# Attention and experts block with adaptive normalization on 8 cores: three token blocks loaded as one transfer behind the key weights, their statistics moved between the key remainders

## The chip, the cores and the metric

The program runs on the 8 cores of one Trainium2 chip. Every core computes one of the 8 sequences (512 tokens of 128 channels) with the same weights; the cores exchange nothing. A time is the device time of the slowest core, in microseconds (us).

## The reference

For every sequence, with six modulation vectors drawn from its condition `c`:

```
mod = silu(c) @ wmod                       # sa, ca, ga, sb, cb, gb
h = layernorm(x) * (1 + ca) + sa
q, k, v = h @ wq.T, h @ wk.T, h @ wv.T     # 128 -> 1024 each, reshaped (not transposed) to 16 heads of 64
x = x + ga * (softmax(q k.T / 8) v) @ wo.T # over the 512 positions of each reshaped head
u = layernorm(x) * (1 + cb) + sb
x = x + gb * (u + 2 shared experts(u) + top 2 of 8 routed experts(u), weighted by their scores)
```

An expert is an RMS norm, 128 to 512, exact gelu, 512 to 128. `ga` and `gb` have their magnitudes lifted to at least 0.25. All is in fp32; the change touches only what lies before the first attention scores.

## The kernel before

The 512 tokens are four blocks ("quads") of 128. The program of each engine is written out by hand, in its own order, with semaphores between them; a block of code at the end of `program` gives each engine its list. After a head, of which all of this text speaks, a loop over 97 slots does the attention and the experts; the scores of tile 0 (`pe_score`, L309) are its first work.

The head, for block 0: SP loads the token block, the first 128 KB of the modulation weights, the key weights in two halves of 256 KB (`wk_loaded`), then wq, wv, the rest of the modulation weights, four small tables and wo (L797 to L809). ScalarE (ACT) loads `c` and, behind it on its own queue, token blocks 1 to 3, one transfer of 64 KB each (L882, L883), and then computes an exponential of `c`.

TensorE (PE) turns the identity matrix 16 times to be busy (L834), forms two modulation columns (L839), transposes the normalized block 0 (L842), turns the identity four more times (L845, `KEEP_WARM`), and computes the keys of block 0 in four groups (`pe_first_k`, L278), the first two from the first half of wk and the other two from the second, each of eight fp32 matmuls, which the trace shows as 16. Then come the queries of block 0 (L265), the transposes of the normalized blocks 1 to 3 (L852) and the slots.

Keys and queries are split into a rounded part and a remainder. ACT writes the rounded part of a key group (L519) and VectorE (DVE) the remainder (`dve_first_k`, L570). Numbered from 0, these are "remainder 0" to "remainder 3" below. In front of a block's normalization (L921) DVE takes its mean and variance (`statistics`: bn_stats L915, bn_aggr L916) and GpSimd (POOL) the reciprocal deviation `rstd` (L982, L983). The DVE program runs strictly in this order: statistics of block 0, silu of `c`, normalization of block 0, modulation columns, statistics 1, a broadcast of silu (`scB`), statistics 2, remainders 0 and 1, statistics 3, remainders 2 and 3, normalizations 1 to 3, and then four query remainders (L565), of which the second frees the first score matmul. Statistics q wait on the load of block q alone.

Of the kernel before, what the change touches and what calls it, by code (L numbers as in the profile page):

```python
# [21 lines left out]
P = 128  # L22
# [6 lines left out]
QUADS, GQ = SEQ // P, P // GT  # L29
# [59 lines left out]
def chain(eng, sem):  # L89

    seen = [0]

    def link(ins):
        seen[0] += 1
        ins.then_inc(sem, 1)
        eng.wait_ge(sem, seen[0])

    return link


def program(nc, dram):
    with ExitStack() as ctx:
        sem = lambda name: ctx.enter_context(nc.semaphore(name))
# [5 lines left out]
        x, hT, hTq = sb("x", [P, QUADS, C]), sb("hT", [P, QUADS, P]), sb("hTq", [P, QUADS, P])  # L109
# [39 lines left out]
        def part(n):  # L149

            return PT[:, n // IT, n % IT, :]
# [19 lines left out]

        c_loaded, small_loaded = sem("c_loaded"), sem("small_loaded")
        wmod_loaded = [sem("wmod_loaded%d" % i) for i in range(2)]
        x_loaded = [sem("x_loaded%d" % q) for q in range(QUADS)]
        wk_loaded = [sem("wk_loaded%d" % i) for i in range(2)]
        wq_loaded, hq_ready, wv_loaded, wo_loaded = sem("wq_loaded"), sem("hq_ready"), sem("wv_loaded"), sem("wo_loaded")
        expert_loaded = [sem("expert_loaded%d" % i) for i in range(RING_W)]
# [26 lines left out]
        def by_group(rows, bank):  # L204
            return bank[rows, :].rearrange("p (c g t) -> p c g t", c=4, g=GQ)

        def into_groups(buf, rows, par, half, odd):

            v = buf[rows, par, :, :].rearrange("p g (c o t) -> p o c g t", o=2, t=GT)
            return v[:, odd, 4 * half:4 * half + 4]  # L210
# [357 lines left out]
        def dve_first_k(dve, n):  # L568
            dve.wait_ge(part_hi, n + 1)
            dve.tensor_tensor(into_groups(KL, slice(0, P), 0, *divmod(n, 2)), by_group(slice(0, P), first_k[n]),  # L570
                              into_groups(KH, slice(0, P), 0, *divmod(n, 2)), ALU.subtract).then_inc(part_lo, 1)
# [224 lines left out]
        @block.sync  # L796
        def _(sp):  # L797
            xr = dram["x"].rearrange("(q p) c -> p q c", p=P)
            sp.dma_start(x[:, 0, :], xr[:, 0, :]).then_inc(x_loaded[0], 16)
            sp.dma_start(wmod[:, 0:2 * C], dram["wmod"][:, 0:2 * C]).then_inc(wmod_loaded[0], 16)  # L800
            for i in range(2):
                cols = slice(i * 4 * P, (i + 1) * 4 * P)
                sp.dma_start(wk[:, cols], dram["wkT"][:, cols]).then_inc(wk_loaded[i], 16)
            sp.dma_start(wq[:], dram["wqT"]).then_inc(wq_loaded, 16)
            sp.dma_start(wv[:], dram["wvT"]).then_inc(wv_loaded, 16)
            sp.dma_start(wmod[:, 2 * C:], dram["wmod"][:, 2 * C:]).then_inc(wmod_loaded[1], 16)
            for name, t in (("cent", cent), ("g2", g2), ("b1", b1), ("b2T", b2T)):
                sp.dma_start(t[:], dram[name]).then_inc(small_loaded, 16)
            sp.dma_start(wo[:], dram["woT"]).then_inc(wo_loaded, 16)  # L809
            sp.wait_ge(mod_done, 2)  # L810
            for e in range(E):
                if e >= RING_W:
                    sp.wait_ge(w_split, 2 * (e - RING_W + 1))
                load_expert(sp, e)
                if e in COPY_BEHIND:
                    copy_keys(sp, COPY_BEHIND.index(e) + 1)
            sp.wait_ge(gT_out, 1)
            sp.dma_start(gates, gT[0:E_R, :]).then_inc(gates_stored, 16)
            sp.wait_ge(gates_stored, 16)
            for s in range(1, SUMS):  # L820
                sp.dma_start(part(s), gates[s - 1, :].partition_broadcast(P)).then_inc(gate_loaded[(s - 1) // 4], 16)  # L821
            out = dram["out"].rearrange("(q p) c -> p q c", p=P)
            for i in range(2):
                half = slice(i * QUADS // 2, (i + 1) * QUADS // 2)
                sp.wait_ge(res_ready, i + 1)
                sp.dma_start(out[:, half, :], x[:, half, :]).then_inc(stored, 16)
            sp.wait_ge(stored, 32)
# [49 lines left out]
        @block.scalar  # L877
        def _(act):
            act.preload_act_table_set("exp_and_others")
            act.dma_start(cT[:], dram["cT"]).then_inc(c_loaded, 16)  # L880
            xr = dram["x"].rearrange("(q p) c -> p q c", p=P)
            for q in range(1, QUADS):  # L882
                act.dma_start(x[:, q, :], xr[:, q, :]).then_inc(x_loaded[q], 16)  # L883
            act.wait_ge(c_loaded, 16)
            act.activation(ec[:], cT[:], ACT.Exp, scale=-1.0).then_inc(exp_c, 1)
            act.wait_ge(modT_ready, 1)
            for q in range(QUADS):

                act.wait_ge(zT_done, min(q, 1) + 1)
                act.activation(hT[:, q, :], ps_z[:, q * P:(q + 1) * P], ACT.Identity, scale=modT[:, 1:2],  # L890
                               bias=modT[:, 0:1]).then_inc(h_ready, 1)
                if q == 0:
                    for n in range(4):
                        act_first_k(act, n)
                    for f in range(2, 4):
                        act_qk(act, 0, f)
            for k in range(LAST):
                act_slot(act, k)
                if k == MOD_AT:
                    act.wait_ge(mod_done, 1)  # L900
                    act.activation(mod[:].rearrange("p k c -> p (k c)"), ps_mod[:], ACT.Copy).then_inc(mod_out, 1)
                if k == MOD_AT + MOD_STEP:
                    act.wait_ge(mod_done, 2)
                    act.activation(modT[:, 2:3], ps_mod[:, 0:1], ACT.Copy).then_inc(mod_out, 1)
            for u in LATE_UNITS:
                act_unit(act, u)

        @block.vector
        def _(dve):
            link = chain(dve, dve_chain)  # L910

            def statistics(q):
                dve.wait_ge(x_loaded[q], 16)
                wait(dve, mv_ready, q)
                link(dve.bn_stats(stats[:], x[:, q, :]))  # L915
                dve.bn_aggr(mv[:, q, :], stats[:]).then_inc(mv_ready, 1)  # L916

            def normalized(q):
                dve.wait_ge(mv_ready, q + 1)
                dve.wait_ge(rstd_ready, q + 1)  # L920
                dve.tensor_scalar(hT[:, q, :], x[:, q, :], mv[:, q, 0:1], rstd[:, q:q + 1], ALU.subtract, ALU.mult  # L921
                                  ).then_inc(z_ready, 1)

            statistics(0)

            dve.wait_ge(exp_c, 1)
            link(dve.tensor_scalar(ec[:], ec[:], 1.0, None, ALU.add))
            link(dve.reciprocal(ec[:], ec[:]))
            dve.tensor_tensor(sc[:], ec[:], cT[:], ALU.mult).then_inc(silu_ready, 1)
            normalized(0)  # L930
            dve.wait_ge(modT_done, 1)
            dve.tensor_copy(modT[:, 0:1], ps_modT[:, 0:1])
            dve.tensor_scalar(modT[:, 1:2], ps_modT[:, 1:2], 1.0, None, ALU.add).then_inc(modT_ready, 1)
            statistics(1)
            dve.wait_ge(silu_ready, 1)
            dve.tensor_copy(scB[:], sc[:].to_broadcast([P, P])).then_inc(silu_ready, 1)
            statistics(2)
            dve_first_k(dve, 0)
            dve_first_k(dve, 1)
            statistics(3)  # L940
            dve_first_k(dve, 2)
            dve_first_k(dve, 3)
            for q in range(1, QUADS):
                normalized(q)
            for f in range(2, 4):
                for odd in range(2):
                    dve_qk(dve, 0, f, odd)
            for k in range(LAST):
                dve_slot(dve, link, k)
                if k in FIRST_V_AT:  # L950
                    for slot in range(2):
                        dve_v(dve, 0, 2 * FIRST_V_AT.index(k) + slot)
                if 0 <= k - MOD_AT - MOD_STEP - 1 < 8:
                    dve_mod(dve, link, k - MOD_AT - MOD_STEP - 1)
                if k == MOD_AT + 12:
                    dve.wait_ge(small_loaded, 64)
                    link(dve.tensor_copy(centH[:], cent[:]))
                    dve.tensor_tensor(centL[:], cent[:], centH[:], ALU.subtract).then_inc(cent_ready, 1)
                    dve.tensor_tensor(b2s[:], b2T[:, 0:1], b2T[:, 1:2], ALU.add)
            for u in LATE_UNITS:  # L960
                dve_unit(dve, u)
            dve_back(dve, 0)
            dve_back(dve, 1)
# [69 lines left out]
```

## Time and profile before

| | us |
|---|---|
| median of 3 runs | 209.89 |
| lowest, highest | 209.39, 210.46 |
| the profiled execution | 209.19 |
| its span, core 6, the slowest | 207.5 |
| spans of the 8 cores | 203.3 to 207.5 |
| PE busy, of that span | 197.6 (95%) |
| ACT, DVE, POOL busy | 163.7, 156.3, 126.7 |

The span runs from the first to the last instruction of a core; the time of the execution lies around it. The busy time of PE is an average over the whole span. In the first slices it is lower, where PE waits for loads and for the other engines, and a matmul's duration depends on the clock that TensorE has at that moment.

### The profile page before, as it was taken

To read this page: it belongs to the slowest core of one execution; us is meant where nothing else is said; L and a number is where in the kernel's file an instruction comes from. 1 tells how busy PE (TensorE), PEld (TensorE's weight loads), DVE (VectorE), ACT (ScalarE), POOL (GpSimd) and SP (SyncE) were. 2 spreads that over 40 slices of the span, in tenths; PEclk is the share of its full clock that TensorE was granted. 3 is DMA by queue.
4 is the path that set the end of the run, shared out by engine and by line. 5 is a ranking of instruction groups with operands and counts; after the bars stand their busy time and mean duration, and the time that the engine had idled before them with its cause. 6 is when DMAs were issued, how large, how long until landed. Compare 5 with 4: busy or idle time off the path is not lost.

```text
span 207.5 us, 4457 instructions; the slowest of 8 cores (203.3 to 207.5 us)
## 1 busy us (share of the span) xinstructions
PE 197.6 (95%) x1484; PEld 158.5 (76%) x1484; DVE 156.3 (75%) x390; ACT 163.7 (79%) x398; POOL 126.7 (61%) x177
## 2 busy tenths in 40 slices
PE   6897999999999999999999999999998999999993
PEld 6795567677687687578677677877988999988792
DVE  1349899999777669887789775746898866699882
ACT  2047789989899679799678987985897999998770
POOL 1412344899998786799778997469188000689400
PEclk9999999999999999999999999999999999999999
DMA  4860059618543124433002031000000008600001
GB/s 67 282 190 0 2 96 193 120 11 194 107 99 103 32 69 103 113 94 104 0 10 91 3 77 29 3 0 3 0 0 0 5 9 219 182 0 2 3 0 52
DMA packets 14023, 13.84 MB, mean 67 GB/s; under 512 B 1576, under 2 KB 10920, under 8 KB 14000
## 3 DMA queue, kind: packets, MB, share of 16 engines
q1 hardware_dynamic: 13424, 13.35, 26.4%
q8 instruction: 12, 0.20, 0.5%
q10 hardware_dynamic: 576, 0.20, 0.4%
q14 instruction: 11, 0.09, 0.2%
HBM read 10.12 MB, written 0.28 MB: 50 GB/s over the span
## 4 chain that ended last, share of the span: by engine, by line
PE 65%; DVE 15%; DMA 9%; ACT 4%; issue 3%; SPq 2%; POOL 2%; DVEq 0%; ACTq 0%
PE bank_o L405 13%; PE bank_s L309 13%; PE bank_t L323 12%; DVE t_KL L701 6%; PE bank_s L423 5%; DMA t_PT<-gates 5%; PE bank_qkv L265 4%; PE bank_yu L360 4%; DMA t_wk<-wkT_dram 3%; PE bank_qkv L292 3%; PE bank_s L278 3%; PE bank_t L450 2%; DVE t_nmax L590 2%; SPq L821 1%; PE bank_qkv L450 1%
## 5 line engine op out<-in xcount | busy, mean ns | idle before, releaser
L755 POOL TENSOR_SCALAR t_prob<-t_prob,t_rden 128x512 f32<-128x512 f32 x64 | 45.3, 710 | 23.6 <-DVE t_rden L603 22.0
L590 DVE TENSOR_REDUCE t_nmax<-bank_s 128x1 f32<-128x512 f32 x64 | 43.8, 685 | 10.8 <-PE bank_s L309 9.7
L701 DVE TENSOR_TENSOR t_KL<-t_prob,t_KH 128x256 fp32r<-128x256 f32 (+1 forms) x68 | 39.2, 598 | 13.3 <-ACT t_KH L557 12.9
L490 ACT ACTIVATE t_prob<-bank_s,t_nmax 128x512 f32<-128x512 f32 x64 | 44.1, 690 | 6.2 <-DVE t_nmax L590 5.4
L505 ACT ACTIVATE t_PT<-bank_t 128x512 f32<-128x512 f32 x64 | 38.2, 598 | 9.3 <-PE bank_t L323 9.0
L548 ACT ACTIVATE t_prob<-bank_s,t_b 128x256 f32<-128x256 f32 (+1 forms) x68 | 34.7, 510 | 8.2 <-PE bank_s L423 7.2
L323 PEld LDWEIGHTS bank_t<-t_ident,t_prob 128*128 128x128 f32 x256 | 30.9, 140 | 10.6 <-POOL t_prob L755 2.1
L323 PE MATMUL bank_t<-t_ident,t_prob 128*128 128x128 f32 x256 | 38.6, 274 | 0.0
L309 PE MATMUL bank_s<-t_KH,t_Q 128*128 128x512 f32 x64 | 31.1, 486 | 1.3 <-DVE t_Q L565 0.9
L405 PE MATMUL bank_o<-t_PT,t_V 128*64 128x256 f32 x256 | 31.2, 385 | 0.0
L557 ACT ACTIVATE t_KH<-t_prob 128x256 fp32r<-128x256 f32 (+1 forms) x68 | 30.3, 447 | 0.0
L309 PE MATMUL bank_s<-t_KL,t_Q 128*128 128x512 f32 x64 | 25.3, 396 | 0.0
L405 PEld LDWEIGHTS bank_o<-t_PT,t_V 128*64 128x64 f32 x256 | 17.0, 136 | 9.5 <-issue 2.0
L997 POOL TENSOR_SCALAR t_PT<-t_PT,t_modT 128x512 f32<-128x512 f32 x8 | 7.1, 900 | 17.6 <-DMA t_PT<-gates 17.6
L309 PEld LDWEIGHTS bank_s<-t_KH,t_Q 128*128 128x128 f32 x64 | 12.3, 192 | 6.0 <-issue 3.1
L423 PE MATMUL bank_s<-t_unH,t_ew1H 128*128 128x256 f32 (+1 forms) x52 | 15.7, 303 | 0.0
L423 PE MATMUL bank_s<-t_unH,t_ew1L 128*128 128x256 f32 (+1 forms) x52 | 15.0, 289 | 0.0
L423 PE MATMUL bank_s<-t_unL,t_ew1H 128*128 128x256 f32 (+1 forms) x52 | 14.9, 286 | 0.0
L603 DVE RECIPROCAL t_rden<-t_den 128x1 f32<-128x1 f32 x64 | 10.0, 157 | 4.7 <-ACT t_prob L490 3.9
L490 ACT ACTIVATION_READ_ACCUMULATOR t_prob<-bank_s,t_nmax 128x1 f32 x64 | 13.1, 204 | 0.0
L309 PEld LDWEIGHTS bank_s<-t_KL,t_Q 128*128 128x128 f32 x64 | 12.2, 191 | 0.3 <-issue 0.2
L423 PEld LDWEIGHTS bank_s<-t_unH,t_ew1H 128*128 128x128 f32 x52 | 9.9, 190 | 0.1
(217 smaller groups left out, 426.8 us busy)
## 6 DMA issues: line engine op xcount, KB each, us to landing
t_raw<-w1r_dram SPq DMA_DIRECT2D x8, 256.0 KB, 2.9
t_raw<-w2r_dram SPq DMA_DIRECT2D x8, 256.0 KB, 3.8
t_PT<-gates SPq DMA_DIRECT2D x8, 256.0 KB, 6.9
t_KH<-t_KH SPq DMA_DIRECT2D x6, 256.0 KB, 3.0
t_KL<-t_KL SPq DMA_DIRECT2D x6, 256.0 KB, 4.0
t_wk<-wkT_dram SPq DMA_DIRECT2D x2, 256.0 KB, 7.3
t_wq<-wqT_dram SPq DMA_DIRECT2D x1, 512.0 KB, 9.1
t_wv<-wvT_dram SPq DMA_DIRECT2D x1, 512.0 KB, 9.8
```

Of the source, the lines that this page charges most:

```text
L309: mm = pe.matmul(bank_s[k % RING_S][:], Q[:, par, slot, i * P:(i + 1) * P], part[:, par, slot, :], start=(part is KH), stop=(part is KL))
L323: mm = pe.transpose(bank_t[kt % RING_T][:, a * P:(a + 1) * P], prob[:, kt % RING_P, a * P:(a + 1) * P], ident[:])
L405: mm = pe.matmul(bank_o[HALF[m], cols], V[:, (g // GQ) % 2, g % GQ, a, :], PT[:, g % GQ, a, cols], start=(a == 0), stop=(a == IT - 1), til ...
L423: mm = pe.matmul(bank_h[u % RING_H][:, 0:n], weights(w, e)[:, h * P:(h + 1) * P], un[:, t0:t0 + n], start=(n_pass == 0), stop=(n_pass == 2))
L490: act.activation(prob[:, r, :], bank_s[k % RING_S][:], ACT.Exp, bias=nmax[:, r:r + 1], accum_out=den[:, r:r + 1]).then_inc(exp_done, 1)
L505: act.activation(PT[:, g % GQ, :, i * P:(i + 1) * P], bank_t[kt % RING_T][:].rearrange("p (a q) -> p a q", a=IT), ACT.Copy).then_inc(t_out, 1)
L548: act.activation(g_buffer(u), bank_h[u % RING_H][:, 0:n], ACT.Gelu, bias=b1[:, b:b + 1]).then_inc(g_ready, 1)
L557: act.activation(GH[:, v % RING_G, 0:n], g_buffer(v), ACT.Copy).then_inc(g_hi, 1)
L590: dve.tensor_reduce(nmax[:, r:r + 1], bank_s[k % RING_S][:], AX.X, ALU.max, negate=True).then_inc(max_done, 1)
L603: dve.reciprocal(rden[:, r:r + 1], den[:, r:r + 1]).then_inc(rden_done, 1)
L701: dve.tensor_tensor(GL[:, v % RING_G, 0:n], g_buffer(v), GH[:, v % RING_G, 0:n], ALU.subtract).then_inc(g_lo, 1)
L755: pool.tensor_scalar(prob[:, r, :], prob[:, r, :], rden[:, r:r + 1], 1.0, ALU.mult, ALU.mult).then_inc(p_scaled, 1)
```

## The change

The three transfers of token blocks 1 to 3 leave ACT's queue. One transfer of all three (192 KB), with one semaphore, stands on SP's queue behind the second half of the key weights and ahead of wq. On DVE the statistics of blocks 1 and 2 move behind remainder 1, and those of block 3 from behind remainder 1 to behind remainder 2. All three wait on the one load. The dummy transposes (L834, L845) are as before.

```diff
-        x_loaded = [sem("x_loaded%d" % q) for q in range(QUADS)]
+        x_loaded, x_rest_loaded = sem("x_loaded"), sem("x_rest_loaded")
@@ SyncE
-            sp.dma_start(x[:, 0, :], xr[:, 0, :]).then_inc(x_loaded[0], 16)
+            sp.dma_start(x[:, 0, :], xr[:, 0, :]).then_inc(x_loaded, 16)
             sp.dma_start(wmod[:, 0:2 * C], dram["wmod"][:, 0:2 * C]).then_inc(wmod_loaded[0], 16)
             for i in range(2):
                 cols = slice(i * 4 * P, (i + 1) * 4 * P)
                 sp.dma_start(wk[:, cols], dram["wkT"][:, cols]).then_inc(wk_loaded[i], 16)
+            sp.dma_start(x[:, 1:, :], xr[:, 1:, :]).then_inc(x_rest_loaded, 16)
             sp.dma_start(wq[:], dram["wqT"]).then_inc(wq_loaded, 16)
@@ ScalarE
             act.dma_start(cT[:], dram["cT"]).then_inc(c_loaded, 16)
-            xr = dram["x"].rearrange("(q p) c -> p q c", p=P)
-            for q in range(1, QUADS):
-                act.dma_start(x[:, q, :], xr[:, q, :]).then_inc(x_loaded[q], 16)
@@ VectorE
             def statistics(q):
-                dve.wait_ge(x_loaded[q], 16)
+                dve.wait_ge(x_rest_loaded if q else x_loaded, 16)
...
             dve.tensor_scalar(modT[:, 1:2], ps_modT[:, 1:2], 1.0, None, ALU.add).then_inc(modT_ready, 1)
-            statistics(1)
             dve.wait_ge(silu_ready, 1)
             dve.tensor_copy(scB[:], sc[:].to_broadcast([P, P])).then_inc(silu_ready, 1)
-            statistics(2)
             dve_first_k(dve, 0)
             dve_first_k(dve, 1)
+            statistics(1)
+            statistics(2)
+            dve_first_k(dve, 2)
             statistics(3)
-            dve_first_k(dve, 2)
             dve_first_k(dve, 3)
```

## Rows read from the trace of the kernel before

**Rows 1.** Cores: span and mean granted TensorE clock of cores 0, 4 and 6.

```profile
core 0: 204.7 us, clock 0.999
...
core 4: 203.3 us, clock 1.000
...
core 6: 207.5 us, clock 1.000
```

**Rows 2.** Timeline, first L309 of cores 4, 0, 6: start us, us, engine, operation [idle <-releaser].

```profile
14.26 0.50 PE L309 MATMUL bank_s<-t_KH,t_Q 128*128 128x512 f32 x1 [0.90 <-DVE t_Q L565]
...
15.96 0.50 PE L309 MATMUL bank_s<-t_KH,t_Q 128*128 128x512 f32 x1 [0.89 <-DVE t_Q L565]
...
18.48 0.50 PE L309 MATMUL bank_s<-t_KH,t_Q 128*128 128x512 f32 x1 [0.89 <-DVE t_Q L565]
```

**Rows 3.** Chain of waits of core 6, its first piece: start us, us, what.

```profile
1.70 6.75 DMA t_wk<-wkT_dram
```

**Rows 4.** Timeline of core 6, 4 to 15 us, by engine.

```profile
4.47 0.29 DVE L915 BATCH_NORM_STATS2 t_stats<-t_x 128x6 f32<-128x128 f32 x1 [4.47 <-DMA t_x<-x_dram]
...
6.77 1.06 PE L845 MATMUL bank_s<-t_ident 128*128 128x128 f32 x4
...
8.50 5.39 PE L278 MATMUL bank_s<-t_hT,t_wk 128*64 128x128 f32 x48 [0.67 <-DMA t_wk<-wkT_dram]
8.68 0.29 DVE L915 BATCH_NORM_STATS2 t_stats<-t_x 128x6 f32<-128x128 f32 x1 [1.42 <-DMA t_x<-x_dram]
...
10.52 0.60 ACT L519 ACTIVATE t_KH<-bank_s 128x512 fp32r<-128x512 f32 x1 [2.98 <-PE bank_s L278]
...
12.22 0.60 ACT L519 ACTIVATE t_KH<-bank_s 128x512 fp32r<-128x512 f32 x1 [1.11 <-PE bank_s L278]
...
13.46 0.28 DVE L915 BATCH_NORM_STATS2 t_stats<-t_x 128x6 f32<-128x128 f32 x1
...
14.32 0.55 POOL L983 TENSOR_TENSOR t_rstd<-t_rstd,t_minus_half 128x1 f32<-128x1 f32 x1
```

**Rows 5.** Timeline of core 0, 7 to 14 us.

```profile
7.52 3.93 PE L278 MATMUL bank_s<-t_hT,t_wk 128*64 128x128 f32 x48
...
9.54 0.60 ACT L519 ACTIVATE t_KH<-bank_s 128x512 fp32r<-128x512 f32 x1 [2.25 <-PE bank_s L278]
...
10.62 0.60 ACT L519 ACTIVATE t_KH<-bank_s 128x512 fp32r<-128x512 f32 x1 [0.48 <-PE bank_s L278]
...
11.50 0.60 ACT L519 ACTIVATE t_KH<-bank_s 128x512 fp32r<-128x512 f32 x1 [0.28 <-PE bank_s L278]
...
11.86 0.28 DVE L915 BATCH_NORM_STATS2 t_stats<-t_x 128x6 f32<-128x128 f32 x1
...
12.28 0.66 DVE L570 TENSOR_TENSOR t_KL<-bank_s,t_KH 128x512 fp32r<-128x512 f32 x1
...
13.61 0.85 DVE L921 TENSOR_SCALAR t_hT<-t_x,t_mv,t_rstd 128x128 f32<-128x128 f32 x3
```

**Rows 6.** Core 7's timeline, then core 1's windows: stretch, length, engines' busy times, PEclk, DMA.

```profile
8.09 5.33 PE L278 MATMUL bank_s<-t_hT,t_wk 128*64 128x128 f32 x48 [0.75 <-DMA t_wk<-wkT_dram]
...
7.86 4.42 PE L278 MATMUL bank_s<-t_hT,t_wk 128*64 128x128 f32 x48 [2.06 <-DMA t_wk<-wkT_dram]
...
8.50:10.00 1.50, 1.50 (x18) 1.50 (x16) 0.04 (x1) 0.11 (x1) 0.74 (x2) 0.50 1.04 327
```

**Rows 7.** Core 6: ACT's loads in the timeline; DMA issues (KB, us to landing).

```profile
1.24 1.41 ACTq L883 DMA_DIRECT2D t_x<-x_dram  x3
...
t_wq<-wqT_dram SPq DMA_DIRECT2D x1, 512.0 KB, 9.1
```

**Rows 8.** Timeline of core 3, 5 to 11 us.

```profile
5.48 0.60 PE L845 MATMUL bank_s<-t_ident 128*128 128x128 f32 x4
...
6.58 1.97 PE L278 MATMUL bank_s<-t_hT,t_wk 128*64 128x128 f32 x32 [0.51 <-DMA t_wk<-wkT_dram]
...
9.22 1.09 PE L278 MATMUL bank_s<-t_hT,t_wk 128*64 128x128 f32 x16 [0.67 <-DMA t_wk<-wkT_dram]
```

**Rows 9.** Windows of core 6, 19 to 26 us: length, busy PE, PEld, DVE, ACT, POOL, PEclk, DMA.

```profile
19.00:26.00 7.00, 7.00 (x60) 4.44 (x60) 6.31 (x15) 5.09 (x12) 3.13 (x9) 1.00 0.00 1
```

## The prediction, before the run

> **What bounds the kernel now.** I read the cores first, since the time is that of the slowest: core 4 spans 203.3 us, core 0 204.7, core 6 207.5, all at a granted clock of 0.999 or 1.000 [rows 1]. Then I asked each when its first score matmul starts: 14.26, 15.96 and 18.48 us [rows 2]. Subtracted, 189.0, 188.7 and 189.0 us are left. So the cores differ in their first 19 us and hardly behind them; the slowest head sets the time, and a microsecond won there is won at the end. The slowest is the profiled one: its span of 207.5 us belongs to an execution of 209.19 us, 1.7 us around the span, and that is 0.7 us under the median of 209.89.
>
> The chain of waits on core 6 starts with the key weights [rows 3]. Its timeline shows the place [rows 4]: the four dummy transposes (L845) end at 7.83, and PE starts the keys (L278) at 8.50, 0.67 us later, released by wk. Token block 2, loaded on ACT's queue, releases DVE at 8.68, 0.18 us behind PE: both loads end together.
>
> The second thing is TensorE's speed. On core 6 the copies of key groups 0 and 1 begin at 10.52 and 12.22: a group of 16 matmuls takes 1.70 us. On core 0 the copies begin at 9.54, 10.62 and 11.50, so the clock rose in group 1 and a group then takes 0.88 us [rows 4, 5]. That is 1.2 against 2.4 GHz, though the granted clock's row reads 1.00 in both; on core 1, whose PE had waited 2.06 us for wk, the row does show the lower level, 0.50 [rows 6]. Core 0 started the keys at 7.52 straight behind its dummies. Core 7 paused 0.75 us for wk and needed 5.33 us for the 48 matmuls that took core 0 3.93 and core 6 5.39 [rows 4 to 6]. So the cores with a pause in front of the keys run them at the lower level far longer, and that costs more than the pause.
>
> **The change, part by part.**
> (a) Three 64 KB loads leave ACT's queue and become one of 192 KB behind both key halves on SP's. By the order of issue the first key half has had before or beside it the first token block (64 KB), 128 KB of modulation weights and the three other blocks (192), with its own 256 KB 640 KB in all; 192 of them go. How much earlier the half lands no row shows. Bounds: nothing (8.45, [rows 3]), and the pace of core 3, whose keys start at 6.58 with the very same queues [rows 8], 1.9 us earlier. Thirty per cent of the 6.75 us between issue and landing would be 2.0 us as an estimate. I take 1 us, the middle; the sum needs only 0.67, since beyond that PE is bound by its dummies.
> (b) SP gets one more issue, about 0.47 us by ACT's three in 1.41 [rows 7]; wq, wv, the second modulation load, four small ones and wo go out that much later. wq took 9.1 us to land [rows 7], from an issue two places behind wk's at 1.70, so at about 11.8, and is read behind all 64 key matmuls, of which 48 end at 13.89: 2 us of cover, 1.6 left. If it were gone, the query matmuls would slip by the 0.47. ACT loses the three issues in front of a wait for c, which comes later than they end: nothing.
> (c) A block's statistics (bn_stats, bn_aggr and their chain wait) take DVE 0.42 us: 11.86 to 12.28 on core 0 [rows 5]. Those of blocks 1 and 2 leave DVE's idle time ahead of the keys and go behind key remainder 1; block 3's go from before to behind remainder 2. From the end of remainder 1 to the first normalization (L921) core 0 takes 11.86 to 13.61 = 1.75 us, back to back with one pair inside. With three that is 1.75 + 0.84 = 2.59 us. POOL's rstd is ready 1.41 us after the start of a pair (13.46 to 14.87, [rows 4]); between the last pair and its own normalization stand the pair's rest, remainder 3 and two normalizations, about 1.6 us: covered.
> (d) The sum for core 6, keys at 7.83 instead of 8.50. If the clock then rises as on core 0, remainder 1 ends at core 0's 11.86 plus the 0.31 of later start, 12.17, and the first normalization is at 14.76. Now it is at 18.48 less the 2.35 us that lie between the two on core 0 (13.61 to 15.96), 16.13: 1.4 us gained. If it rises only behind group 1, remainder 1 ends at 13.46 - 0.67 = 12.79, normalization 15.38: 0.75 gained. If it rises as late as now, the last groups wait for PE and about 0.3 is left. I take 1.2, near core 0's row, as the pause that separates the two cores is what goes. Core 0 gets later: 11.86 + 2.59 = 14.45 for 13.61, 0.84 lost, but its head ends 2.5 us before core 6's. What is late next is DVE's row of remainders and statistics, not the load. 207.5 - 1.2 = 206.3 us of span, 208.0 for that execution; on the median 209.89 - 1.2 = 208.7 us.
> (e) The wait for the one large load holds remainders 2 and 3, the normalizations, POOL's rstd behind them and every later block. It can't end before wk's second half, for which PE waited on core 3 until 9.22 [rows 8], and should before wq's 11.8. On core 6 remainder 1 ends at 12.2 or later: no wait. On core 3 it ends by 10.9 at the latest (6.58 and core 0's 4.34), perhaps a microsecond sooner, and may wait for half a microsecond, with 4 us to spare against core 6.
>
> A rule of the Trainium skill (TensorE: Matmul & The Clock Gate, Part 4: PE-mode transpose) speaks against (d): transposes don't count as PE work for the gate. By it the dummies keep nothing up, only the start of the keys matters, and 0.3 to 0.75 us would be left. The row differs: core 3's four dummies took 0.60 us against core 6's 1.06, so the clock had risen there with little but transposes on PE [rows 4, 8].
>
> **Rivals.**
> 1. The key half lands no sooner. For it: core 3 had it early with x on ACT's queue, so much of core 6's delay has another cause. Against it: on core 6 block 2 and the key half end together. Then core 6 keeps groups of 1.70 us, in whose pauses the statistics hide, and only the last pair delays remainder 3, by 0.1 us: 210.0. The Trainium skill (DMA: Bandwidth & Descriptors, Issuing engines are not separate DMA queues) supports it: all issuers feed the same engines, a move saves issue time alone.
> 2. More is gained. The first block releases DVE on core 6 at 4.47 only, and its dummies start at 6.77 where core 3's start at 5.48 [rows 4, 8]. If ACT's loads did that too, core 6's dummies end about 0.5 us sooner, as core 7's (8.09 less 0.75): 1.8 us gained with core 0's clock, 208.1.
> 3. Slower. Place: DVE between remainder 1 and the first query remainder. Price: 0.84 us on each core whose clock is up before group 2, as on core 0, and PE's pause before the first score, 0.89 us behind L852 [rows 2], has as much more in front of it; a pause of 2.06 us went with the lower level on core 1. From 19 to 26 us PE is busy 7.00 of 7.00 us [rows 9], so a stretch at half speed as long as core 6's two slow groups (3.4 us) would cost up to 1.7. It decides where the slowest core has no pause to give back: 209.9 + 0.84 = 210.7, with a fallen clock 212.4.
>
> **How the numbers follow.** Forecast 0.42; rival 1 0.28; rival 2 0.14; rival 3 0.16. A measurement of this kernel can tell about 0.5% (1.05 us) from no change. The forecast's own range is 208.2 to 209.6 us, gains of 1.7 to 0.3. Two thirds of it and all of rival 2 count as faster: 0.42. Same: the rest of the forecast, rival 1, and a third of rival 3 (its 0.84 us alone): 0.47. Slower: 0.11. The range leaves out 2 in 10: 207.5, rival 2 with half a microsecond over, to 210.7, rival 3 without the clock.
>
> **What would show it.** On late cores L278 starts within 0.2 us of the end of L845, with no pause for wk; copies at L519 come 0.88 us apart from group 2 on; remainder 1 to L921 takes 2.6 us on quick cores; first score of the slowest near 17.3. Rival 1: L278 of the slowest still released by t_wk. Rival 3: a clock row of 0.50 between 15 and 20 us. A wait of L915 for x on the slowest core would break (e), and spans that don't leave 189 us behind the first score would break my first step.

## The result and the profile after

The changed kernel took 210.45 us (median of 20 runs, 208.77 to 211.39), the kernel before, run in turn with it, 209.6 (20 runs, 207.76 to 210.8). The ratio is 1.0052, with a 95% interval of 1.0032 to 1.0073: slower by about half a per cent, where 0.6% faster had been forecast. On another chip, called the last chip below, the medians were 209.89 against 208.99, 1.0043 [1.0008, 1.0079]. In many executions of the experiments two or more of the cores ran at a lower mean granted clock, mostly about 0.86, or one die took over 1% longer than the other; such executions are left out of every time and ratio below, and where hardly any others were left the mean span of the cores without it stands in place of a time.

The profiled execution of the changed kernel took 209.11 us, one of its quicker ones, its slowest core 207.3. The cores of after, span and granted clock; before had 204.7, 203.3 and 207.5 on the first two and on its slowest [rows 1]:

```profile
core 0: 207.3 us, clock 0.978
...
core 4: 204.7 us, clock 0.994
...
core 6: 205.7 us, clock 0.987
```

The chain of core 0 begins, as before, with the key weights, which take 0.96 us less than the 6.75 us of [rows 3], those of core 6, the slowest before; on core 0 itself the keys start as they did before:

```profile
1.71 5.79 DMA t_wk<-wkT_dram
```

The timeline of core 0 of after (start us, us, engine, operation, idle time and releaser), to be laid beside [rows 5], the same core before, whose keys start at the same moment:

```profile
7.54 2.84 PE L278 MATMUL bank_s<-t_hT,t_wk 128*64 128x128 f32 x48 [0.65 <-DMA t_wk<-wkT_dram]
...
8.69 0.60 ACT L519 ACTIVATE t_KH<-bank_s 128x512 fp32r<-128x512 f32 x1 [1.91 <-PE bank_s L278]
...
9.56 0.60 ACT L519 ACTIVATE t_KH<-bank_s 128x512 fp32r<-128x512 f32 x1 [0.28 <-PE bank_s L278]
...
10.80 0.28 DVE L913 BATCH_NORM_STATS2 t_stats<-t_x 128x6 f32<-128x128 f32 x1
...
12.19 1.06 PE L265 MATMUL bank_o<-t_hTq,t_wq 128*128 128x128 f32 x8
...
12.40 0.29 DVE L913 BATCH_NORM_STATS2 t_stats<-t_x 128x6 f32<-128x128 f32 x1
...
13.40 1.10 DVE L919 TENSOR_SCALAR t_hT<-t_x,t_mv,t_rstd 128x128 f32<-128x128 f32 x3
13.48 0.56 POOL L981 TENSOR_TENSOR t_rstd<-t_rstd,t_minus_half 128x1 f32<-128x1 f32 x1
...
14.55 0.55 PE L853 MATMUL bank_t<-t_ident,t_hT 128*128 128x128 f32 x3 [1.31 <-DVE t_hT L919]
...
15.99 0.50 PE L309 MATMUL bank_s<-t_KH,t_Q 128*128 128x512 f32 x1 [0.89 <-DVE t_Q L565]
...
16.56 1.67 PE L265 MATMUL bank_qkv<-t_hT,t_wk 128*128 128x128 f32 x8
17.88 0.77 PE L309 MATMUL bank_s<-t_KH,t_Q 128*128 128x512 f32 x1
...
20.59 0.50 PE L309 MATMUL bank_s<-t_KH,t_Q 128*128 128x512 f32 x1
```

Three things are to be seen. The two copies stand 0.87 us apart: the keys run at the upper level from the first group, and the 48 matmuls take 2.84 us where they took 3.93 [rows 5]. DVE's row behind remainder 1 is longer, 10.80 to 13.40, and the gain of the keys is spent there: the first score starts at 15.99, where it was 15.96 [rows 2]. And PE, with the queries done at 13.25, waits 1.31 us for the normalizations and 0.89 for a query remainder. Behind the first score the matmuls take half as long again: eight at L265 need 1.67 us where those at 12.19 took 1.06, a score 0.77 instead of 0.50.

The windows of the same core (from:to, us, busy time of PE, PEld, DVE, ACT, POOL with instructions, PEclk, DMA share, GB/s):

```profile
13.00:14.50 1.50, 0.24 (x3) 0.05 (x1) 1.35 (x4) 1.45 (x3) 0.87 (x3) 1.00 0.26 98
14.50:16.00 1.50, 0.56 (x4) 0.32 (x4) 1.41 (x3) 1.19 (x4) 0.30 (x1) 1.00 0.00 0
16.00:17.00 1.00, 1.00 (x6) 0.91 (x7) 0.97 (x2) 0.29 (x1) 0.85 (x4) 0.91 0.00 0
17.00:20.00 3.00, 3.00 (x20) 1.89 (x23) 1.95 (x4) 1.69 (x3) 0.18 (x2) 0.50 0.00 0
```

PE was busy 0.80 of the 3 us up to 16.00, and from about 16.8 on the granted clock is 0.50, the lower level (1.2 GHz), for 3.4 us in which PE has no idle time. Below, a core whose row shows 0.50 between 13 and 22 us is called fallen. From the first to the fourth score, core 0 takes 6.26 us; before it took 4.69. For all cores, worked out from the spans and the L309 rows of their timelines:

```
                     first score         first to fourth score  span less first score
before, 8 cores      14.26 to 18.48      4.68 to 4.84           188.7 to 189.7
after, core 0        15.99               6.26                   191.3
after, other 7       15.06 to 16.07      4.67 to 4.69           189.6 to 190.7
```

So this execution of after has no late head: its latest first score is at 16.07, 2.4 us sooner than before's. (In two other profiles of the same kernel, below, the latest are at 17.19 and 17.50.) Its slowest core is the one whose scores ran slowly.

### The profile page after: what moved, and what is told of

The parts are those of the page before. It is cut to its first block, busy times and chain, and to the rows that moved or that the text cites. A ratio compares the mean times of both kernels' runs of the same rounds, so it can differ in the third digit from the quotient of the medians.

```text
span 207.3 us, 4455 instructions; the slowest of 8 cores (204.7 to 207.3 us)
## 1 busy us (share of the span) xinstructions
PE 197.0 (95%) x1484; PEld 158.4 (76%) x1484; DVE 155.9 (75%) x390; ACT 164.2 (79%) x398; POOL 127.0 (61%) x177
## 4 chain that ended last, share of the span: by engine, by line
PE 81%; DVE 7%; ACT 3%; DMA 3%; issue 2%; POOL 2%; SPq 0%; DVEq 0%; ACTq 0%
PE bank_s L309 14%; PE bank_o L405 13%; PE bank_t L323 12%; PE bank_s L423 12%; PE bank_t L450 6%; PE bank_qkv L265 6%; PE bank_yu L360 4%; PE bank_qkv L292 3%; DMA t_wk<-wkT_dram 3%; DVE t_KL L701 2%; PE bank_qkv L450 2%; PE bank_o L450 2%; PE bank_s L450 2%; DVE t_nmax L590 1%; PE bank_s L278 1%
## 5 line engine op out<-in xcount | busy, mean ns | idle before, releaser
L309 PE MATMUL bank_s<-t_KH,t_Q 128*128 128x512 f32 x64 | 31.4, 491 | 1.3 <-DVE t_Q L565 0.9
L309 PE MATMUL bank_s<-t_KL,t_Q 128*128 128x512 f32 x64 | 25.6, 399 | 0.0
L309 PEld LDWEIGHTS bank_s<-t_KH,t_Q 128*128 128x128 f32 x64 | 12.4, 194 | 6.0 <-issue 3.3
L309 PEld LDWEIGHTS bank_s<-t_KL,t_Q 128*128 128x128 f32 x64 | 12.4, 194 | 0.3 <-issue 0.2
```

What stands on the lines that cost most here:

```text
L309: mm = pe.matmul(bank_s[k % RING_S][:], Q[:, par, slot, i * P:(i + 1) * P], part[:, par, slot, :], start=(part is KH), stop=(part is KL))
```

## The experiments

Two theories stood against each other. The row theory: the statistics, put into DVE's full row, make the head later by their own time, and no more. The clock theory: they also lengthen PE's pause in front of the first score, the clock falls, and the scores run slowly. The loads are a third part, which both say is a gain.

**The statistics alone, loads as before.** The kernel before with only the order on DVE changed:

```diff
-            statistics(1)
             dve.wait_ge(silu_ready, 1)
...
-            statistics(2)
             dve_first_k(dve, 0)
             dve_first_k(dve, 1)
-            statistics(3)
+            statistics(1)
+            statistics(2)
             dve_first_k(dve, 2)
+            statistics(3)
             dve_first_k(dve, 3)
```

> The kernel before with the statistics in their new places and the loads as they were. Theory A (the statistics on DVE cost the time; the profile of after shows 2.60 us from the end of key remainder 1 to the first normalization and another 0.25 us in the normalizations, which wait for rstd): cores whose key groups come 0.88 us apart have their first score 1.0 to 1.1 us later than in the kernel before, measured from their first key matmul, and their PE pause before it grows by as much; cores with groups 1.70 us apart only 0.1 to 0.3. Median 0.4 to 1.0 us above before. Rival B (the moved load costs the time, by coming late or by delaying wq): no slower than before, within 0.3 us. Of the clock: if the longer pause is what lets it fall, some cores show 0.50 near 16 to 20 us here too.

36 of its cores spanned 207.05 us on average, 44 of the kernel before beside it 205.76. It was run again on another chip.

> Statistics in their new places, loads as before, once more. Theory A: slowest of the five, 1.0 to 2.0 us above before. Rival B: the same as before.

It took 210.95 us against 209.31, ratio 1.0076 [1.0047, 1.0106]: the statistics alone are slower than the kernel before. By the middle value they are slower than the whole change as well, but the chips differ and the intervals overlap. Six of the 8 profiled cores fell to the lower level, as core 6; its timeline and windows:

```profile
15.47 0.55 PE L852 MATMUL bank_t<-t_ident,t_hT 128*128 128x128 f32 x3 [1.30 <-DVE t_hT L921]
16.92 0.80 PE L309 MATMUL bank_s<-t_KH,t_Q 128*128 128x512 f32 x1 [0.90 <-DVE t_Q L565]
```

```profile
17.00:20.00 3.00, 3.00 (x11) 2.78 (x12) 1.96 (x3) 0.33 (x2) 0.97 (x5) 0.50 0.00 0
```

These cores took 6.1 to 6.3 us from the first to the fourth score, the two that had kept the clock 4.7 and 4.8. The pause of 1.30 us in front of the transposes is 0.21 or less on every core of the profile before.

**The loads alone**, after with the statistics in their old places (the reverse of the DVE part of the diff above):

> The kernel after with the statistics back in their old places, so that those of blocks 1 and 2 wait for the one load before key remainder 0. If the load lands when core 7 of the kernel after shows it (DVE released at 10.66 us), remainder 0 starts about 11.7 us, the first normalization is at about 11.7 + 4 x 0.61 + 0.6 = 14.7 us, some 1.3 us later than after's 13.4, and the first score near 17.1: 1 to 1.5 us slower than after, 1.5 to 2.5 slower than before. If the load lands about 9 us, as soon as the second key half, the time is that of after or less. The start of the keys (L278) is then the pure effect of the loads: theory: at most 7.7 us on all cores as in after; rival: spread to 8.5 us as in before.

> Loads as in after, statistics in their old places, once more. In the first look its keys began at 6.25 to 7.62 us on the eight cores, where kernels with the old loads had 6.61 to 8.99; the large load released DVE at 8.7 to 10.7. Theory A: within 0.5 us of before or up to 1.0 faster, and 0.5 to 1.5 faster than after. Rival B: as slow as after, since DVE waits for the load instead of doing the statistics late.

Neither gives a usable time. The mean spans are 205.37 us of 6 cores for the first (before beside it 205.76) and 205.83 of 26 for the second (before 205.36): no gain is seen. What the traces show is what the strict order costs when the load is late. Core 6 of the first:

```profile
10.73 0.29 DVE L913 BATCH_NORM_STATS2 t_stats<-t_x 128x6 f32<-128x128 f32 x1 [4.56 <-DMA t_x<-x_dram]
```

Statistics 1 stand ahead of all remainders, so DVE idled for 4.56 us until 10.73, while the keys had begun at 7.46. With the load at the end of the weights the statistics can't stay where they were; the two parts of the change belong together. The late load can make PE pause as well: of the 16 profiled cores of the two runs five fell, behind pauses of 0.53 to 1.01 us in front of the transposes, one of them (1.01 us) among the six cores that count here.

**Dummies against the fall.** If the clock theory holds, work on PE in the pause must take the loss away, though it does nothing for DVE's row. Ten transposes of the identity behind the queries and six behind the transposes of blocks 1 to 3:

```diff
                 pe_qk(pe, 0, f)
+            for i in range(10):
+                pe.transpose(bank_t[1][:, 0:P], ident[:], ident[:])
             pe.wait_ge(z_ready, QUADS)
...
             mm.then_inc(zT_done, 1)
+            for i in range(6):
+                pe.transpose(bank_t[1][:, 0:P], ident[:], ident[:])
```

> The kernel after with 10 more dummy transposes behind the query matmuls and 6 behind the transposes of blocks 1 to 3, so that PE is busy in the pause before the first score. Theory A (a longer PE pause lets the clock fall to 0.50 near 16.8 us on one or more cores, as on core 0 of after, where the fourth score came 4.6 us behind the first instead of 3.0): no core shows 0.50 between 13 and 22 us, and the slowest core gains: 0.8 to 1.6 us under after's 210.45, so ratio to before 0.998 to 1.003 . Rival B (the fallen clock is beside the path): same as after, ratio 1.004 to 1.006. Rival C: the dummies delay L853 and cost 0.2 to 0.7 us more.

(The 4.6 and 3.0 us in it are the way from the first to the third score; to the fourth it is 6.26 and 4.69 us.)

> The same 16 dummy transposes in the kernel before. Its pause is shorter (0.4 us before the transposes of blocks 1 to 3 on core 6), and no core of its profile fell there. Theory A: nothing gained, 0 to 0.4 us lost by the dummies, ratio 1.000 to 1.002. Rival: if the clock falls there in other executions of the kernel before too, it gains 0.3 to 1 us, ratio 0.995 to 0.998.

22 cores of after with dummies averaged 205.98 us, 30 of before with dummies 205.51 and before itself 205.76. So no harm of the dummies is seen in the kernel before, and there is little there for them to mend. On the last chip, with after as it is, after with dummies and the statistics alone with dummies all beside the same runs of before:

> The kernel after, as the mark for the next two on one chip. So far 22 of its 32 cores at full granted level (no 0.81 stretch) had a mean clock of 0.993 or less, that is a stretch at 0.50, against 29 of 160 of the kernel before beside it. Theory A: the same here, and if the chip is undisturbed 0.4 to 0.8% above before.

> The kernel after with the 16 dummy transposes in PE's pause, again. Theory A (the fallen clock, 1.5 us between the first and the fourth score, is the larger part of the loss): at most a quarter of its cores with a mean clock under 0.993, and 1.0 to 1.5 us faster than after, so within 0.3% of before. Rival B (DVE's longer row alone): no faster than after.

> Statistics in the new places, loads as before, and the 16 dummies in the pause. It holds DVE's longer row (1.1 us) without the fallen clock. Theory A: 1.0 to 1.7 us faster than stats_only (ratio 1.0076), so 0 to 0.3% above before. Rival B: stays at 0.6 to 0.8% above before, if the row and not the clock is what costs.

```
                               median   ratio to before (median 208.99)
after                          209.89   1.0043 [1.0008, 1.0079]
after with dummies             208.46   0.9975 [0.9949, 1.0001]
statistics alone, with dummies 209.44   1.0033 [1.0001, 1.0065]
```

The dummies take 1.4 us off the changed kernel. Core 6 of it, timeline and windows:

```profile
14.57 1.25 PE L852 MATMUL bank_t<-t_ident 128*128 128x128 f32 x10
...
16.42 0.82 PE L858 MATMUL bank_t<-t_ident 128*128 128x128 f32 x6
...
17.48 0.50 PE L309 MATMUL bank_s<-t_KH,t_Q 128*128 128x512 f32 x1 [0.24 <-DVE t_Q L565]
```

```profile
13.00:14.50 1.50, 1.50 (x16) 1.50 (x15) 1.43 (x6) 1.00 (x3) 1.25 (x4) 1.00 0.11 36
14.50:16.00 1.50, 1.32 (x13) 1.08 (x11) 1.34 (x4) 1.45 (x3) 0.87 (x3) 1.00 0.00 0
...
17.00:20.00 3.00, 2.76 (x27) 1.90 (x29) 2.90 (x5) 1.62 (x5) 1.33 (x6) 1.00 0.00 0
```

This is the latest head of its profile, 17.48, and its fourth score follows 4.68 us later at the upper level; core 0 of after began its scores 1.5 us sooner and came to its fourth no sooner (22.25 against 22.16). Over the profiles, with the moved statistics 15 of 32 cores fell; with dummies besides, 1 of 22; in kernels whose statistics stand at or near their old places, 1 of 30 without dummies and none of 8 with them. The pause goes with it: the 15 had waited 0.87 to 1.31 us in front of the transposes; six others had waited as long and kept the clock; of the eleven with 0.71 us or less none fell. All executions, most of them not profiled, point the same way by their mean clocks, which a stretch of 3.4 us at 0.50 takes to 0.992, wherever it lies. On the last chip, on the die without the second dip that is told of at the end, 18 of 40 cores of after are at 0.992 or less and span 207.2 us on average, the others 204.8. With dummies it is 4 of 48, in the kernel before 19 of 128, where the stretch can be at the keys, as on core 1 of its profile [rows 6].

The clock theory is borne out. The row theory is right too, as far as it goes: without a fall the statistics alone still cost 0.33%, 0.7 us, though the interval of that ratio all but touches 1.

**The changed kernel once more**, beside the statistics alone and the loads alone:

> The kernel after once more, to stand beside the others on one chip. Theory A: the moved statistics are the loss and the moved loads a small gain, so after lies between loads_only and stats_only, 0.5 to 1.2 us above before; cores whose clock was not lowered by a die-wide throttle fall in groups by their mean clock (1.000, 0.992, 0.984: none, one or two stretches at 0.50), and the kernels with the moved statistics hold more cores with 0.984. Rival B: the loss is a thing of one chip, here after is within 0.3 us of before.

Only core spans can be given: 206.84 us on average of 32 cores, 206.66 of 78 of the statistics alone, 205.83 of 26 of the loads alone, 205.36 of before. After was expected between the two parts and isn't; on this chip no gain from the loads shows beside the moved statistics. Of the six profiled cores that count, four fell. On the same die, core 3 fell and core 1 didn't, which prices a fall: 6.28 against 4.69 us from the first to the fourth score, 1.6 us. Core 3's windows and then core 1's:

```profile
15.00:16.00 1.00, 0.00 (x0) 0.00 (x0) 0.86 (x4) 0.95 (x3) 0.55 (x1) 1.00 0.01 4
...
18.00:20.00 2.00, 2.00 (x11) 1.91 (x9) 1.55 (x3) 0.00 (x0) 0.61 (x4) 0.50 0.00 0
```

```profile
18.00:20.00 2.00, 2.00 (x24) 0.86 (x26) 1.95 (x4) 1.95 (x5) 0.00 (x0) 1.00 0.00 0
```

The same two microseconds, full on both cores, hold 11 matmuls on one and 24 on the other.

**A load between the halves.** If the loads are a gain and the full row is the loss, then the one load should stand behind the first key half, so that it is there before DVE's row fills, and the statistics go back into DVE's idle time:

```diff
                 sp.dma_start(wk[:, cols], dram["wkT"][:, cols]).then_inc(wk_loaded[i], 16)
-            sp.dma_start(x[:, 1:, :], xr[:, 1:, :]).then_inc(x_rest_loaded, 16)
+                if i == 0:
+                    sp.dma_start(x[:, 1:, :], xr[:, 1:, :]).then_inc(x_rest_loaded, 16)
```

> loads_only with the one load between the two key halves instead of behind them. Theory: DVE is released about 1 us sooner than in loads_only (8 to 9 us), the second key half lands 0.5 us later and still in time for key group 2; first score about 14.7 to 15.7 us on all cores, 1 us before after's, and the fastest of the five: 0.5 to 1.5 us under before. Rival: the first key half and the load finish together, so L278 starts 0.5 us later and PE's pause before it grows; then no faster than loads_only.

It took 208.1 us against 209.31, ratio 0.9958 [0.993, 0.9985]: faster than the kernel before, and, by the intervals, than the changed one on its two chips. No core of its profile fell. A last form puts statistics 1 and 2 behind remainder 0, where DVE waits for the copy of group 1:

> x_between (0.42% under before) with the statistics of blocks 1 and 2 behind key remainder 0 instead of before it, so that the wait for the load (to 8.5 to 10.2 us) lies beside one remainder. Theory: on cores whose load lands later than 9 us the first score is up to 0.6 us sooner, elsewhere nothing; 0 to 0.4 us under x_between, 0.4 to 0.6% under before, and no stretch at 0.50 between 13 and 22 us. Rival: the pairs are back to back with the remainders and lengthen DVE's row by 0.4 us: no faster than x_between.

It took 207.83 against 208.99, ratio 0.9949 [0.9925, 0.9973], and no core of its profile fell. The two forms can't be told apart by their intervals. Core 0 of the last:

```profile
7.30 1.97 PE L278 MATMUL bank_s<-t_hT,t_wk 128*64 128x128 f32 x32 [0.92 <-DMA t_wk<-wkT_dram]
...
10.06 1.09 PE L278 MATMUL bank_s<-t_hT,t_wk 128*64 128x128 f32 x16 [0.78 <-DMA t_wk<-wkT_dram]
...
13.31 0.85 DVE L920 TENSOR_SCALAR t_hT<-t_x,t_mv,t_rstd 128x128 f32<-128x128 f32 x3
14.21 0.55 PE L854 MATMUL bank_t<-t_ident,t_hT 128*128 128x128 f32 x3 [0.21 <-DVE t_hT L920]
```

The load now delays the second key half, for which PE waits 0.78 us at 10.06. That wait shows no cost in this core's head: the keys' start is followed by the first score 8.35 us later, where it was 8.44 in the kernel before; the pause before the transposes is back to 0.21 us and the normalizations to 0.85.

## Why the prediction was wrong

**The first step held where the clock held.** The span less the first score is 189.6 to 190.7 us on the cores of after that kept their clock early, against 188.7 to 189.7 before; it broke where the clock fell (191.3). The 0.9 us by which those cores' mean is longer (190.0 for 189.2) goes with a lowered clock late in the span, told of at the end: in the two other profiles of the same kernel the cores without either dip leave 188.1 to 190.0.

**(a) The key weights: sooner, but not by the path that was told.** Over all profiles, the keys start at 7.51 us on average and at 8.99 at the latest with the old loads (40 cores), at 7.07 and 7.90 with the new ones (56 cores). The 1 us that was taken is what came off the latest; off the average it is 0.4. So rival 1's mechanism, a half that lands no sooner, falls, although its sign came and the forecast's didn't: on core 0, the slowest, wk still releases the keys, 0.65 us behind the dummies, and so it does on six of the eight cores, up to 1.26 us behind. That the keys would be bound by the dummies alone doesn't hold, for the dummies end sooner too, at 7.07 at the latest where core 6 had 7.83. That is what rival 2 told of: over all profiles the first block releases DVE at 3.70 at the latest with the new loads, at 4.47 with the old. Its further gain of time didn't come.

In time the loads are worth 1.0033 less 0.9975, 1.2 us, between the two kernels with moved statistics and dummies on the last chip; on the chip of the changed kernel's third profile no such gain showed. It is not the forecast's 1.2, which had the longer row already paid. With the row as it was, 1.75 us, the forecast's sum gives 16.13 less 13.92 (12.17 and 1.75), 2.2 us; about half of it came. With the longer row and without the fall, the change gains 0.25%, 0.5 us, for the 1.2.

One reason is in the traces: the slow clock of the keys was put down to the pause in front of them, and it can stay without the pause. Core 3 of the third profile (the changed kernel once more):

```profile
6.45 1.06 PE L846 MATMUL bank_s<-t_ident 128*128 128x128 f32 x4
...
7.44 4.47 PE L278 MATMUL bank_s<-t_hT,t_wk 128*64 128x128 f32 x48
...
9.46 0.60 ACT L519 ACTIVATE t_KH<-bank_s 128x512 fp32r<-128x512 f32 x1 [2.25 <-PE bank_s L278]
...
11.08 0.60 ACT L519 ACTIVATE t_KH<-bank_s 128x512 fp32r<-128x512 f32 x1 [1.02 <-PE bank_s L278]
```

The keys follow the dummies at once, the first two copies stand 1.62 us apart, and the first score is at 17.50. With the new loads, 15 cores had such slow dummies (1.0 us or more for the four) and less than 0.2 us of pause; on 11 of them the first two copies are 1.25 to 1.71 us apart. On 25 of the 27 cores whose dummies took less than 0.7 us they are 0.87 or 0.88 apart, with pauses of up to 1.5 us. Quick keys go with quick dummies more than with a short pause; what makes the dummies quick stays open.

By the Trainium skill (DMA: Bandwidth & Descriptors, Issuing engines are not separate DMA queues), transfers of all issuers run on the same 16 engines and interleave, and issuing from several engines at once saves issue time alone. The keys' 7.07 for 7.51 us agree with that: the move also changed the order, so that 192 KB no longer interleave with the key halves. Whether the order gave the gain, or the one transfer in place of three, was not separated.

**(b) wq: the cover was smaller than said.** With quicker keys, wq is waited for on four cores of after by 0.58 us or more, up to 1.45 us on core 7:

```profile
10.66 0.29 DVE L913 BATCH_NORM_STATS2 t_stats<-t_x 128x6 f32<-128x128 f32 x1 [0.52 <-DMA t_x<-x_dram]
...
11.97 1.16 PE L265 MATMUL bank_yu<-t_hTq,t_wq 128*128 128x128 f32 x8 [1.45 <-DMA t_wq<-wqT_dram]
```

The prediction took the cover from the slowest core before, whose keys end at 13.89, while the change is what makes them end sooner. It did no harm to the first score here: on cores 1, 5 and 6, which waited too, it follows the keys' start by 8.43 to 8.53 us, on cores 0 and 2, which hardly did, by 8.45, since DVE's row ends later than the queries.

**(c) The statistics: mis-sized.** Remainder 1 to the first normalization is 2.60 us for the 2.59 worked out. But the step called POOL's rstd covered. It isn't: the last pair's reciprocal is ready 1.64 us behind the start of the pair (12.40 to 14.04, core 0), not 1.41, and the three normalizations take 1.10 us where they took 0.85 [rows 5]. From the end of remainder 1 to the first score it is 5.19 us for 4.10 before: 1.09, not 0.84.

**(d) The sum: the step that failed.** Its base is right: core 6's 18.48 is gone, and the latest first score is at 16.07, 17.19 and 17.50 in the three profiles of the changed kernel, where 17.3 was forecast. It took the head as the whole price, though, and let what lies behind the first score stand at 189 us. The longer row widens PE's pause (0.21 to 1.31 us in front of the transposes), the clock falls on about half the cores, and each of them pays 1.6 us over the next 5. Rival 3 named that place and a price of up to 1.7, gave it the fallen clock only as a tail, and 0.16 in all. It also tied it to the slowest core and not to chance per core: where each core falls about every second time, at least one of eight nearly always has fallen. In all three profiles with moved statistics, no dummies and no core left out, the slowest core is a fallen one: 207.3 us (of 204.7 to 207.3), 207.6 (of 203.5 to 207.6) and 209.4 (of 203.9 to 209.4). From the ratios of the last chip the account is

```
loads, with DVE's row and no fall   0.9975 - 1.0033 = -0.58%   -1.2 us
DVE's row alone, no fall            1.0033 - 1      = +0.33%   +0.7
the fall                            1.0043 - 0.9975 = +0.68%   +1.4
                                           together   +0.43%   +0.9
```

against +0.52% on the first chip; each term has an uncertainty of 0.5 us or more, and the second takes the dummies in themselves at nothing, as the kernel before showed roughly. The fall is clear of noise; of DVE's row alone that can hardly be said. Without the fall the time would have come out inside the forecast's range, and still with less than half of the forecast's gain.

**(e) The large load: right in place.** DVE waited for it on some cores, 0.52 us on core 7 above, ahead of statistics 1. That core's first score comes 9.05 us behind the start of its keys, 0.6 later than on the others, but at 15.86, sooner than core 0's, as the step had it.

**The rule on transposes.** Sixteen transposes of the identity, nothing else, kept the clock up on 21 of 22 cores where 15 of 32 had lost it. By the rule of the Trainium skill (TensorE: Matmul & The Clock Gate, Part 4: PE-mode transpose) that they don't count as PE work, they would have changed nothing. The measurement decides: these fp32 transposes count.

## What to carry to other kernels

A pause of an engine has two prices, its own length and what the clock does behind it; where dense work starts right behind, look at the clock row of every core for the microseconds that follow, not only at the start of that work. Work that moves out of an idle stretch into a full row is paid in full, together with the latency of the engine behind it, and the cover of a step must be read as the change leaves it, not as the slowest core had it. Where a load is moved, put it so that what hangs on it fits the idle time that is left: between the two key halves the same load was worth 0.4 to 0.5%, at their end with the statistics behind it it cost 0.5%.

## What the runs showed of the hardware

- TensorE fell to its lower level behind pauses of 1.31 and 0.89 us with three transposes between them, PE busy 0.80 of 3 us, and on core 0 of after it fell 0.8 us into the dense work and stayed there for 3.4 us without an idle moment. That is not the same on every core: core 4 of after on the last chip has 0.58 in the row from 15.50 to 16.00, so it fell before its first score at 15.75.
- With the same kernel and the same pause a core may fall or not (of 21 cores with 0.87 to 1.31 us in front of the transposes 15 did); the neighbour on the die may do otherwise.
- A second dip had not been expected. On core 0 of after (windows):

```profile
175.00:190.00 15.00, 15.00 (x71) 12.97 (x70) 12.14 (x17) 12.57 (x25) 12.44 (x12) 0.82 0.23 86
```

  All its cores show a lowered clock there, 0.82 to 0.94, none of the profile before, which has 1.00. But the statistics alone with dummies, a kernel with the old loads, and the fastest of all (207.83 us) have it on one die only, where the span behind the first score is 0.3 to 0.7 us longer than on the other die. The Trainium skill (TensorE: Matmul & The Clock Gate, Part 1: The HAM clock gate (the "warmup" mystery)) tells of a limit that takes a die to 13/16, 0.81, once three of its cores run dense matmuls; here eight cores ran them for some 155 us at 1.00 before it came, and in some executions it never did. What sets it off stays open. It bears on the size of the loss: on the first chip every execution of after has mean clocks of 0.986 or less on one die, and of the kernel before only the profiled execution has its clocks on record, so part of the 0.52% there may be this dip. On the last chip the kernel before has such low means too, on two or more cores of one die in 31 of 32 executions, so the 0.43% there is not explained by it.
